# A macaron attention block on Trainium2: relative logits and their band stored with the four heads of a group interleaved

## The chip, the cores and the metric

The kernel runs on the 8 NeuronCores of one Trainium2 chip. Each core does half of one of four sequences, and no core waits for another. The metric is the device time of the slowest core in microseconds. The kernel is written instruction by instruction: each engine has its own list, and semaphores order the lists against each other.

## The reference

Four sequences of 512 tokens, 128 channels, all in float32. Half a feed-forward block is added, then attention, then half a feed-forward block again:

```
x = x + 0.5 * ffn(layernorm(x))      # gated experts, 8 of width 352, top 2, and a shared one
x = x + attention(layernorm(x))
x = x + 0.5 * ffn(layernorm(x))
```

The attention has 16 heads of 8 channels and a learned relative term, which reaches 99 tokens to each side:

```
used   = padded rel_emb                          # [H, 2L-1, 8]
logits = einsum('lbhd,hmd->lbhm', q_pos, used)   # one logit per query, head and distance
logits outside the reach  += -1e8
pos    = logits shifted so that column k - q of row q stands at key k
probs  = softmax(q k^T / sqrt(8) + pos);   out = probs v
```

What lies beyond the reach is masked away, so a tile of 128 queries needs only the keys within 100 tokens of it. The shift (row q of the relative logits moves q places) is what the changed code does.

## The kernel before, in words

**Work of a core.** A core has 256 query tokens in two query tiles of 128 (`QT` = 2; `qt` counts them), a halo of 100 more keys, and runs three feed-forward jobs: one for the tokens whose queries the relative term uses and the halo, one for its own tokens, and one after the attention for its own tokens. Most TensorE time goes to the three jobs (L950, L951, L954 up, L987 down).

**Relative logits.** A step `piece` makes the relative logits of two heads for one query tile: TensorE multiplies 128 queries by 200 columns for each (L1029), and ScalarE copies 2 x 199 of them out of PSUM into the tile `rl` (L870, places given by `piece_move`). There are 8 pieces per query tile, 16 in all. Of the 16 heads, `j` = h // 4 is the group and h % 4 the place in the group. The pieces of the first query tile run within the second feed-forward job, those of the second tile after it. `rl` is [128, 16 heads, 230]: 16 columns of -1e8, 199 logits, 15 columns of -1e8. GpSimd writes the padding once (L547, L548).

**The shift through HBM.** The queue of SyncE (SP) sends `rl` to the scratch tensor `rel_rows` (L490), once for heads 0 to 7 and once for heads 8 to 15 of each query tile, as soon as four pieces are copied. Row p is put at p * (ROW + 1), with ROW = 16 * 230. Reading back with a pitch of ROW then shifts every row by one column against the one before it. When both writes of a tile have landed (L493), eight loads (L500) bring the band back into the tile `band`, each for 16 queries (`GROUP`), 16 heads and the window of keys that these queries see: 215 columns for each load of the second query tile, 115 to 215 for those of the first. The ordered list of the queue is:

```
for qt in range(QT):
    for a in range(2):  wait for 4 pieces;  write 8 heads to rel_rows      # L488, L490
    wait until both writes have landed                                       # L493
    for a in range(8):  load 16 queries x 16 heads x window into the band    # L500
```

The copies of the second tile into `rl` also wait until the first tile's write has left it (L867). The band shares its memory with the weights w1 and w3, and is cleared to -1e8 before (`clear`).

**Scores.** The order of the head loop is written out in `head_steps`, four heads at a time. TensorE makes the dot products q k of a head (L1050, step `dot`). VectorE adds the head's row of the band to them and takes the row's maximum in one instruction (L723, step `score`), 228 keys a row in the first query tile and 328 in the second; the subtraction of the maximum goes to VectorE for even heads (L731) and GpSimd for odd ones (L561). TensorE transposes the result (L1063), ScalarE takes the exponential (L877), TensorE multiplies by v (L1085). Only the first score of each query tile waits for its eight loads. A dot product waits for the score four heads before it. Between the groups of the second query tile stand the steps that finish the first: the normalisation of its output (L737, L739 on VectorE, then a transpose on TensorE, L1099), the residual add (L745), the layer norm (L596, L602, L604, L527, L613) and its transpose (L927).

Of the kernel before, what the change touches and what calls it, by code (L numbers as in the profile page):

```python
# [6 lines left out]
ALU = mybir.AluOpType  # L7
# [5 lines left out]
P = 128  # L13
# [4 lines left out]
H, HD = 16, 8  # L18
# [67 lines left out]
QL = GROUP  # L86
QP = QL + NREL + QL - 1
ROW = H * QP
QS = P * (ROW + 1)
QW = NREL + GROUP  # L90

KEYS = [(max(0, qt * P - HALO), min(NK, (qt + 1) * P + HALO) - max(0, qt * P - HALO)) for qt in range(QT)]
# [225 lines left out]
def build_program(nc):  # L318
# [12 lines left out]
    with ExitStack() as ctx:  # L331
        def sb(name, shape, dt=F32):
            return ctx.enter_context(nc.sbuf_tensor(name, shape, dt))
# [10 lines left out]

        band = sb("band", [P, max(2 * WUP, BAND_AT[-1])])
        w1 = band[:, 0:WUP]; w3 = band[:, WUP:2 * WUP]
        skew = [band[:, BAND_AT[qt]:BAND_AT[qt + 1]].rearrange("p (h w) -> p h w", h=H) for qt in range(QT)]

        small = sb("small", [P, SMALL_AT[-1]])
        gate, part, bq, bk, tri = (small[:, c0:c1] for c0, c1 in zip(SMALL_AT, SMALL_AT[1:]))  # L350
# [28 lines left out]
        q_afar = sb("q_afar", [P, NJ, NQ], F32R); q = sb("q", [P, NJ, NQ], F32R); k = sb("k", [P, NJ, NK], F32R)  # L379
        v = sb("v", [P, 3, H, VW])  # L380

        rl = sb("rl", [P, H, QP])
        rel, rel_rest = (rl[:].rearrange("p h r -> p (h r)")[:, i * NJ * RW:(i + 1) * NJ * RW] for i in range(2))
        sc = [sb("sc0", [P, SC_RING[0], KEY_TILES[0] * P]),
              weight[:].rearrange("p e w -> p (e w)")[:, 0:SC_RING[1] * KEY_TILES[1] * P].rearrange("p (n k) -> p n k", n=SC_RING[1])]
        smax = sb("smax", [P, SMAX_RING]); orec = sb("orec", [P, H])
# [67 lines left out]

        def piece_move(m):
            qt, pair = divmod(m, PAIRS)
            heads = rl[:].rearrange("p (a b g) r -> p a g b r", b=2, g=4)
            return (heads[:, pair // 4, pair % 4, :, QL:QL + NREL],
                    bank[:, misc_bank("piece", m), 0:2 * RW].rearrange("p (t r) -> p t r", t=2)[:, :, 0:NREL])

        def score_slot(n):
# [7 lines left out]
        @block.sync  # L469
        def _(sp):  # L470
            tiles = x_d.rearrange("(t p) d -> p t d", p=P)
            sp.dma_start(x[:, HALO_TILE:NT, :], tiles[:, HALO_TILE:NT, :]).then_inc(s_x[0], 16)
            for i, (a, b) in enumerate(PARTS):
                if i == 3:
                    sp.dma_start(x[:, 0:HALO_TILE, :], tiles[:, 0:HALO_TILE, :]).then_inc(s_x[1], 16)
                c0, c1 = UNIT_AT[a], UNIT_AT[b]
                sp.dma_start(w1[:, c0:c1], w1_d[:, c0:c1]).then_inc(s_w[i], 16)  # L477
                sp.dma_start(w3[:, c0:c1], w3_d[:, c0:c1]).then_inc(s_w[i], 16)
                for n, (a2, b2) in enumerate(W2_PARTS):
                    if a2 == a:  # L480
                        sp.dma_start(w2[:, a2:b2, :], w2_d[:, a2:b2, :]).then_inc(s_w2[n], 16)
            sp.dma_start(rel, rel_d).then_inc(s_rel, 16)
            sp.dma_start(wide[:], wide_d).then_inc(s_wide, 16)

            sp.wait_ge(s_pad, 2)
            for qt in range(QT):
                for a in range(2):
                    sp.wait_ge(s_rl, qt * PAIRS + 4 * a + 4)  # L488
                    dst = bass.AP(scratch.tensor, scratch.offset + qt * QS + 8 * a * QP, [[ROW + 1, P], [1, 8 * QP]])
                    sp.dma_start(dst, rl[:, 8 * a:8 * a + 8, :].rearrange("p h r -> p (h r)")).then_inc(s_rw[qt][a], 16)  # L490
                sp.wait_ge(s_neg, len(CLEAR_AT))
                for written in s_rw[qt]:
                    sp.wait_ge(written, 16)  # L493
                for a in range(P // GROUP):
                    c0 = max(GROUP * a, WIN_AT[qt])
                    width = GROUP * a + QW - c0
                    src = bass.AP(scratch.tensor, scratch.offset + qt * QS + GROUP * a * (ROW + 1) + QL - 1 + c0 - GROUP * a,
                                  [[ROW, GROUP], [QP, H], [1, width]])
                    dst = skew[qt][GROUP * a:GROUP * (a + 1), :, c0 - WIN_AT[qt]:c0 - WIN_AT[qt] + width]
                    sp.dma_start(dst, src).then_inc(s_sk[qt], 16)  # L500
            for t in OWN:
                sp.wait_ge(s_add, len(ADDS) - len(OWN) + t + 1)
                sp.dma_start(out_d[t * P:(t + 1) * P, :], x[:, t, :]).then_inc(s_out, 16)
            sp.wait_ge(s_out, 16 * len(OWN))

        @block.gpsimd
        def _(pool):
            nc.gpsimd.memset(mhalf[:], -0.5).then_inc(s_half, 1)

            def fill(qt):  # L510
                k0, count = KEYS[qt]
                for c0, c1 in ((0, k0), (k0 + count, KEY_TILES[qt] * P)):
                    if c0 < c1:
                        nc.gpsimd.memset(sc[qt][:, :, c0:c1], NEG).then_inc(s_fill, 1)

            fill(0)

            nc.gpsimd.memset(v[:], 1.0).then_inc(s_ones, 1)
            def low_weights(i):
                c = slice(UNIT_AT[PARTS[i][0]], UNIT_AT[PARTS[i][1]])  # L520
                pool.wait_ge(s_whi[0], i + 1)
                nc.gpsimd.tensor_tensor(w1_lo[:, c], w1[:, c], w1_hi[:, c].bitcast(F32), ALU.subtract).then_inc(s_wlo[0], 1)

            def rsqrt(n):
                pool.wait_ge(s_ve, n + 1)
                nt = len(NORMS[n])
                nc.gpsimd.tensor_tensor(rstd[:, n, 0:nt], ve[:, n, 0:nt], mhalf[:, 0:nt], ALU.pow).then_inc(s_rstd, 1)  # L527

            def weigh(j, u):
                n, w, m = unit_number(j, u), WIDTH[j], ROWS[u]  # L530
                at = (weighed(n) - 1) % GC_RING
                if weighed(n) > GC_RING:

                    pool.wait_ge(s_y, weighing(weighed(n) - GC_RING) + 1)
                if len(UNITS[u]) > 1:
                    pool.wait_ge(s_joined, JOINS.index(("join", j, u)) + 1)
                else:
                    pool.wait_ge(s_weight, COMBS.index(("spread", j, UNITS[u][0][0])) + 1)
                pool.wait_ge(s_g, n + 1)
                nc.gpsimd.tensor_tensor(gc[0:m, at, 0:w], g[0:m, n % G_RING, 0:w], weight[0:m, UNITS[u][0][0], 0:w],  # L540
                                        ALU.mult).then_inc(s_gc, 1)

            def pad():


                pool.wait_ge(s_relr, 3)
                nc.gpsimd.memset(rl[:, :, 0:QL], NEG).then_inc(s_pad, 1)  # L547
                nc.gpsimd.memset(rl[:, :, QL + NREL:QP], NEG).then_inc(s_pad, 1)  # L548

            def clear(i):  # L550

                if i == 1:

                    for done in s_wlo:
                        pool.wait_ge(done, len(PARTS))
                nc.gpsimd.memset(band[:, CLEAR_AT[i][0]:CLEAR_AT[i][1]], NEG).then_inc(s_neg, 1)

            def low(n):
                pool.wait_ge(s_sc, n + 1)
                at = scored(n)  # L560
                nc.gpsimd.tensor_tensor(at, at, smax[:, n % SMAX_RING:n % SMAX_RING + 1].broadcast_to(at.shape),  # L561
                                        ALU.subtract).then_inc(s_low[1], 1)

            pool.wait_ge(s_half, 1)
            for kind, *i in STEPS:
                if kind == "rsqrt":
                    rsqrt(*i)
                    if i[0] == 3:

                        pool.wait_ge(s_wide, 16)  # L570
                        pool.wait_ge(s_add, len(JOBS[0]) + len(JOBS[1]))
                        nc.gpsimd.tensor_tensor(xb[:], x[:, 0:QT, :], bp.unsqueeze(1).broadcast_to([P, QT, D]),
                                                ALU.add).then_inc(s_xb, 1)
                        fill(1)
                if kind == "low_part":
                    low_weights(*i)
                if kind == "weigh":
                    weigh(*i)
                if kind == "pad":
                    pad()  # L580
                if kind == "clear":
                    clear(*i)
                if kind == "low" and i[0] % 2:
                    low(*i)

        @block.vector
        def _(dve):
# [126 lines left out]
            def score(n):  # L714
                qt, h = divmod(n, H)
                k0, count = KEYS[qt]
                if h == 0:
                    dve.wait_ge(s_sk[qt], 16 * (P // GROUP))
                    dve.wait_ge(s_fill, FILLS)
                if n >= min(SC_RING):  # L720
                    dve.wait_ge(s_t, n - min(SC_RING) + 1)
                dve.wait_ge(s_s, n + 1)
                nc.vector.tensor_tensor_reduce(scored(n), bank[:, DOT_BANK + n % ROWS_OF_HEADS, 0:count],  # L723
                                               skew[qt][:, h, :], 1.0, -3e38, ALU.add, ALU.max,
                                               smax[:, n % SMAX_RING:n % SMAX_RING + 1]).then_inc(s_sc, 1)

            def low(n):
# [439 lines left out]
```

## Time and profile before

| what | value |
|---|---|
| median of 3 runs | 199.38 us (199.36 to 200.68) |
| profiled execution, its time | 199.16 us |
| span of its slowest core (core 3) | 197.3 us |
| spans of the 8 cores | 193.6 to 197.3 us |
| TensorE (PE) busy | 166.7 us, 84% of the span |
| VectorE (DVE), ScalarE (ACT), GpSimd (POOL) busy | 87.6, 96.5, 86.7 us |
| DMA | 9361 packets, 13.55 MB |

The page and the answers are of core 3. A busy engine isn't necessarily what sets the end; the chain that ended last says what did. The time of the whole execution holds 1.9 us around the span.

### The profile page before, as it was taken

The numbers are of one execution on the slowest core, as the hardware profiler recorded it, in microseconds if no ns is written. First come the engines' busy times: TensorE is split into PE (matmuls) and PEld (weight loads), VectorE is DVE, ScalarE is ACT, GpSimd is POOL, SyncE is SP. The second block draws the span as 40 slices with busy tenths as digits, with TensorE's granted clock in tenths as the row PEclk, the third lists the DMA queues.
The fourth block names the chain that finished last, engine by engine and source line by source line (L and its number), as shares of the span: only waits on it lengthen the run. The fifth ranks groups of instructions, "written<-read, shape, count | busy, mean of one in ns | idle before, by whom it ended". The sixth has DMA issues, their size and how long they took to land.

```text
span 197.3 us, 3317 instructions; the slowest of 8 cores (193.6 to 197.3 us)
## 1 busy us (share of the span) xinstructions
PE 166.7 (84%) x1070; PEld 135.7 (69%) x1070; DVE 87.6 (44%) x285; ACT 96.5 (49%) x240; POOL 86.7 (44%) x117
## 2 busy tenths in 40 slices
PE   0396999999999999999899699019996789999993
PEld 0295988788887988879485455016765469899981
DVE  1428546648623554343324773036551037433330
ACT  3256457556453366778658455003352614554440
POOL 3283587584899284254220152015331010666560
PEclk9999699999999999999958979755596999999999
DMA  4999800000000000027399669930000000000000
GB/s 99 245 322 316 287 8 0 3 0 0 5 0 0 0 3 0 0 119 266 53 147 213 254 85 118 122 36 0 3 0 2 5 0 0 3 0 0 0 3 28
DMA packets 9361, 13.55 MB, mean 69 GB/s; under 512 B 1152, under 2 KB 7808, under 8 KB 9344
## 3 DMA queue, kind: packets, MB, share of 16 engines
q1 hardware_dynamic: 9056, 13.23, 29.3%
q8 instruction: 9, 0.15, 0.3%
q10 hardware_dynamic: 288, 0.11, 0.2%
q14 instruction: 8, 0.07, 0.1%
HBM read 9.44 MB, written 3.90 MB: 68 GB/s over the span
## 4 chain that ended last, share of the span: by engine, by line
PE 61%; DMA 17%; DVE 6%; ACT 5%; SPq 5%; issue 4%; POOL 1%; DVEq 0%; ACTq 0%; POOLq 0%
PE bank L987 16%; PE bank L950 10%; PE bank L951 9%; PE bank L954 9%; DMA band<-rel_rows 6%; DMA rel_rows<-rl 6%; DMA band<-w_in 4%; PE bank L1063 4%; PE bank L969 3%; PE bank L1085 2%; SPq L500 2%; PE bank L1029 2%; PE bank L1011 1%; PE bank L915 1%; SPq L477 1%
## 5 line engine op out<-in xcount | busy, mean ns | idle before, releaser
L540 POOL TENSOR_TENSOR g<-g,weight 128x256 f32<-128x256 f32 (+1 forms) x66 | 52.2, 812 | 44.2 <-DVE g L687 20.1
L950 PE MATMUL bank<-xhi,w_hi 128*128 128x256 f32 (+1 forms) x144 | 57.3, 398 | 3.0 <-DVE g L687 2.0
L687 DVE TENSOR_TENSOR g<-th,bank 128x256 f32<-128x256 f32 (+1 forms) x66 | 29.6, 453 | 46.3 <-ACT th L805 41.5
L805 ACT ACTIVATE th<-bank 128x256 f32<-128x256 f32 (+1 forms) x72 | 29.6, 411 | 40.4 <-PE bank L954 36.9
L987 PE MATMUL bank<-g,w 128*128 128x256 f32 (+1 forms) x144 | 46.8, 412 | 0.5 <-POOL g L540 0.4
L951 PE MATMUL bank<-xhi,w_lo 128*128 128x256 f32 (+1 forms) x144 | 44.1, 307 | 0.0
L954 PE MATMUL bank<-xlo,w_hi 128*128 128x256 f32 (+1 forms) x144 | 44.0, 306 | 0.0
L950 PEld LDWEIGHTS bank<-xhi,w_hi 128*128 128x128 f32 x144 | 28.1, 195 | 8.0 <-DVE g L687 2.5
L951 PEld LDWEIGHTS bank<-xhi,w_lo 128*128 128x128 f32 x144 | 28.2, 196 | 3.4 <-issue 0.2
L954 PEld LDWEIGHTS bank<-xlo,w_hi 128*128 128x128 f32 x144 | 28.1, 195 | 0.1
L877 ACT ACTIVATE g<-bank 128x256 f32<-128x256 f32 (+1 forms) x32 | 12.9, 436 | 25.5 <-PE bank L1063 24.9
L987 PEld LDWEIGHTS bank<-g,w 128*128 128x128 f32 x144 | 22.5, 189 | 2.4 <-POOL g L540 1.4
L561 POOL TENSOR_TENSOR weight<-weight,smax 128x328 f32<-128x328 f32 x8 | 6.5, 813 | 20.0 <-DVE smax L723 20.0
L1050 PE MATMUL bank<-k,q 32*128 32x228 f32 (+1 forms) x32 | 6.1, 466 | 10.3 <-DVE smax L723 10.3
L723 DVE CUSTOM_DVE_ANT_0 weight<-bank,band 128x328 f32<-128x328 f32 x16 | 7.4, 494 | 16.4 <-DMA band<-rel_rows 10.4
L527 POOL TENSOR_TENSOR rstd<-ve,mhalf 128x3 f32<-128x3 f32 (+2 forms) x6 | 4.2, 706 | 20.2 <-DVE ve L604 20.2
L1050 PEld LDWEIGHTS bank<-k,q 32*128 32x128 f32 x32 | 3.2, 219 | 13.1 <-issue 10.3
L561 POOL TENSOR_TENSOR sc<-sc,smax 128x228 f32<-128x228 f32 x8 | 4.8, 595 | 16.9 <-DVE smax L723 16.9
L969 PE MATMUL bank<-ident,spread 128*128 128x128 f32 x56 | 10.5, 283 | 0.0
L927 PE MATMUL bank<-ident,xn 128*128 128x128 f32 x7 | 2.0, 362 | 10.1 <-DVE xn L613 10.0
L1085 PE MATMUL bank<-g,v 128*32 128x128 f32 (+1 forms) x160 | 10.3, 331 | 0.2 <-ACT g L877 0.2
L779 ACT CAST w_hi<-band 128x384 fp32r<-128x384 f32 (+3 forms) x16 | 7.7, 505 | 4.9 <-DMA band<-w_in 4.9
(99 smaller groups left out, 232.2 us busy)
## 6 DMA issues: line engine op xcount, KB each, us to landing
rel_rows<-rl SPq DMA_DIRECT2D x4, 920.0 KB, 7.9
band<-rel_rows SPq DMA_DIRECT2D x9, 215.0 KB, 9.4
band<-w_in SPq DMA_DIRECT2D x10, 192.0 KB, 6.5
w<-w_in SPq DMA_DIRECT2D x2, 384.0 KB, 7.6
wide<-wide_in SPq DMA_DIRECT2D x1, 768.0 KB, 10.8
band<-w_in SPq DMA_DIRECT2D x2, 256.0 KB, 7.7
w<-w_in SPq DMA_DIRECT2D x1, 512.0 KB, 8.8
band<-w_in SPq DMA_DIRECT2D x2, 224.0 KB, 8.1
```

The source lines that it names most:

```text
L540: nc.gpsimd.tensor_tensor(gc[0:m, at, 0:w], g[0:m, n % G_RING, 0:w], weight[0:m, UNITS[u][0][0], 0:w], ALU.mult).then_inc(s_gc, 1)
L561: nc.gpsimd.tensor_tensor(at, at, smax[:, n % SMAX_RING:n % SMAX_RING + 1].broadcast_to(at.shape), ALU.subtract).then_inc(s_low[1], 1)
L687: nc.vector.tensor_tensor(to, th[0:m, n % TH_RING, 0:w], h3, ALU.mult).then_inc(s_g, 1)
L805: nc.scalar.activation(th[0:m, n % TH_RING, 0:w], bank[0:m, b1, c1:c1 + w], ACT.Silu).then_inc(s_th, 1)
L877: nc.scalar.activation(pT[:, n % PT_RING, 0:w], bank[:, TURN_BANK + n % 2, 0:w], ACT.Exp).then_inc(s_pT, 1)
L950: mm(out, hi_w[:, cols], hi_x, start=True, stop=False)
L951: mm(out, lo_w[:, cols], hi_x, start=False, stop=False)
L954: ins = mm(out, hi_w[:, cols], lo_x, start=False, stop=True)
L969: ins = nc.tensor.transpose(bank[:, b, i * P:(i + 1) * P], comb[:, i, e:e + 1].broadcast_to([P, P]), ident[:])
L987: mm(bank[:, Y_BANK, 0:w], w2[0:m, u, :], hidden, start=(u == 0), stop=(u == NU - 1)).then_inc(s_y, 1)
L1050: mm(bank[:, DOT_BANK + row, 0:count], q[r, j, qt * P:(qt + 1) * P], k[r, j, k0:k0 + count], start=True, stop=True).then_inc(s_s, 1)
L1085: ins = mm(bank[VW * row:VW * (row + 1), O_BANK[part], j * P:(j + 1) * P], v[0:m, kt, n % H, :], pT[0:m, n % PT_RING, kt * P:(kt + 1) * P] ...
```

## The change

Within each group of four heads the heads become the innermost dimension. `rl` turns from [128, 16, 230] into [128, 4, 230, 4], the band of a query tile from [128, 16 heads, keys] into [128, 4, keys, 4]. The pitch of a row in `rel_rows` becomes ROW + 4 for the write and stays ROW for the read, so that a row moves by four elements, one column of four heads. A load's innermost run is then 4 * window elements, and there are 4 of them per query in place of 16. ScalarE writes `rl` and VectorE reads the band with a step of four elements.

```diff
-QS = P * (ROW + 1)
+QS = P * (ROW + 4)
...
-        skew = [band[:, BAND_AT[qt]:BAND_AT[qt + 1]].rearrange("p (h w) -> p h w", h=H) for qt in range(QT)]
+        skew = [band[:, BAND_AT[qt]:BAND_AT[qt + 1]].rearrange("p (j w r) -> p j w r", j=NJ, r=4) for qt in range(QT)]
...
-        rl = sb("rl", [P, H, QP])
+        rl = sb("rl", [P, NJ, QP, 4])
...
         def piece_move(m):
             qt, pair = divmod(m, PAIRS)
-            heads = rl[:].rearrange("p (a b g) r -> p a g b r", b=2, g=4)
-            return (heads[:, pair // 4, pair % 4, :, QL:QL + NREL],
+            return (rl[:, 2 * (pair // 4):2 * (pair // 4) + 2, QL:QL + NREL, pair % 4],
...
-                    dst = bass.AP(scratch.tensor, scratch.offset + qt * QS + 8 * a * QP, [[ROW + 1, P], [1, 8 * QP]])
-                    sp.dma_start(dst, rl[:, 8 * a:8 * a + 8, :].rearrange("p h r -> p (h r)")).then_inc(s_rw[qt][a], 16)
+                    dst = bass.AP(scratch.tensor, scratch.offset + qt * QS + 8 * a * QP, [[ROW + 4, P], [1, 8 * QP]])
+                    sp.dma_start(dst, rl[:, 2 * a:2 * a + 2].rearrange("p j q r -> p (j q r)")).then_inc(s_rw[qt][a], 16)
...
-                    src = bass.AP(scratch.tensor, scratch.offset + qt * QS + GROUP * a * (ROW + 1) + QL - 1 + c0 - GROUP * a,
-                                  [[ROW, GROUP], [QP, H], [1, width]])
-                    dst = skew[qt][GROUP * a:GROUP * (a + 1), :, c0 - WIN_AT[qt]:c0 - WIN_AT[qt] + width]
-                    sp.dma_start(dst, src).then_inc(s_sk[qt], 16)
+                    src = bass.AP(scratch.tensor, scratch.offset + qt * QS + GROUP * a * (ROW + 4) + 4 * (QL - 1 + c0 - GROUP * a),
+                                  [[ROW, GROUP], [4 * QP, NJ], [1, 4 * width]])
+                    dst = skew[qt][GROUP * a:GROUP * (a + 1), :, c0 - WIN_AT[qt]:c0 - WIN_AT[qt] + width, :]
+                    sp.dma_start(dst.rearrange("p j w r -> p j (w r)"), src).then_inc(s_sk[qt], 16)
...
-                nc.gpsimd.memset(rl[:, :, 0:QL], NEG).then_inc(s_pad, 1)
-                nc.gpsimd.memset(rl[:, :, QL + NREL:QP], NEG).then_inc(s_pad, 1)
+                nc.gpsimd.memset(rl[:, :, 0:QL, :], NEG).then_inc(s_pad, 1)
+                nc.gpsimd.memset(rl[:, :, QL + NREL:QP, :], NEG).then_inc(s_pad, 1)
...
-                                               skew[qt][:, h, :], 1.0, -3e38, ALU.add, ALU.max,
+                                               skew[qt][:, h // 4, :, h % 4], 1.0, -3e38, ALU.add, ALU.max,
```

## Rows read from the trace of the kernel before

**Rows 1.** The page: span, DMA strip of 40 slices, and the chain that ended last.

```profile
span 197.3 us, 3317 instructions; the slowest of 8 cores (193.6 to 197.3 us)
...
DMA  4999800000000000027399669930000000000000
...
PE 61%; DMA 17%; DVE 6%; ACT 5%; SPq 5%; issue 4%; POOL 1%; DVEq 0%; ACTq 0%; POOLq 0%
PE bank L987 16%; PE bank L950 10%; PE bank L951 9%; PE bank L954 9%; DMA band<-rel_rows 6%; DMA rel_rows<-rl 6%; DMA band<-w_in 4%; PE bank L1063 4%; PE bank L969 3%; PE bank L1085 2%; SPq L500 2%; PE bank L1029 2%; PE bank L1011 1%; PE bank L915 1%; SPq L477 1%
```

**Rows 2.** The chain in order of time, 86 to 135: start us, us, what.

```profile
101.79 0.51 ACT rl L870
...
102.31 11.91 DMA rel_rows<-rl
...
114.30 0.55 SPq L500
...
118.70 12.82 DMA band<-rel_rows
```

**Rows 3.** Timeline, 131 to 167 us: start, us, instruction, idle before and its releaser.

```profile
131.55 0.50 DVE L723 CUSTOM_DVE_ANT_0 weight<-bank,band 128x328 f32<-128x328 f32 x1 [10.38 <-DMA band<-rel_rows]
...
132.20 2.10 PE L1050 MATMUL bank<-k,q 32*128 32x328 f32 x4 [8.73 <-DVE smax L723]
...
139.13 0.50 DVE L723 CUSTOM_DVE_ANT_0 weight<-bank,band 128x328 f32<-128x328 f32 x1 [2.94 <-PE bank L1050]
...
142.45 0.18 PEld L1099 LDWEIGHTS bank<-ident,g 128*128 128x128 f32 x1 [0.38 <-DVE g L739]
...
147.40 0.29 DVE L745 TENSOR_TENSOR x<-bank,xb 128x128 f32<-128x128 f32 x1
...
149.65 0.37 PE L927 MATMUL bank<-ident,xn 128*128 128x128 f32 x1 [1.94 <-DVE xn L613]
```

**Rows 4.** Line L490: ns min/median/max, first and last start; us to landing.

```profile
L490 SPq DMA_DIRECT2D rel_rows<-rl x4: 320/328/582, 86.6 to 102.3; - x4
...
DMA to landing us min/median/max: 4.5/7.9/11.9
```

**Rows 5.** Line L500, the band loads.

```profile
L500 SPq DMA_DIRECT2D band<-rel_rows x16: 551/592/630, 95.2 to 118.7; - x16
```

**Rows 6.** DMA queues from 118 to 128 us, GB/s in 40 slices of 0.25 us.

```profile
GB/s 189 100 110 96 103 110 124 193 117 107 96 120 103 107 148 210 107 96 103 96 107 107 196 107 114 110 96 107 107 169 148 103 107 107 103 110 144 182 100 103
DMA packets 1487, 1.22 MB, mean 122 GB/s; under 512 B 92, under 2 KB 1486, under 8 KB 1486
```

**Rows 7.** DMA queues from 96.5 to 100 us.

```profile
DMA packets 862, 0.44 MB, mean 125 GB/s; under 512 B 301, under 2 KB 862, under 8 KB 862
```

**Rows 8.** DMA queues from 2 to 4 us.

```profile
DMA packets 859, 0.39 MB, mean 194 GB/s; under 512 B 198, under 2 KB 856, under 8 KB 859
```

**Rows 9.** DMA queues from 3 to 22 us.

```profile
DMA packets 3539, 5.39 MB, mean 284 GB/s; under 512 B 506, under 2 KB 2634, under 8 KB 3539
```

**Rows 10.** DMA issues from 114 to 114.6 us: KB each, median us to landing.

```profile
band<-rel_rows SPq DMA_DIRECT2D x1, 215.0 KB, 4.5
```

**Rows 11.** Line L547, one of the two padding memsets.

```profile
L547 POOL MEMSET rl<- x1: 315/315/315, 56.8 to 56.8; 128x256 f32 x1
```

**Rows 12.** Tile `band`, 85 to 150 us: the scores of the first and second query tile.

```profile
L723 DVE CUSTOM_DVE_ANT_0 sc<-bank,band x16: 382/388/396, 111.7 to 120.5; 128x228 f32<-128x228 f32 x16
L723 DVE CUSTOM_DVE_ANT_0 weight<-bank,band x16: 490/494/499, 131.5 to 146.7; 128x328 f32<-128x328 f32 x16
```

**Rows 13.** ScalarE's groups from 80 to 91 us: the copies of pieces.

```profile
L870 ACT COPY rl<-bank 128x398 f32<-128x398 f32 x8 | 3.6, 497 | 1.2 <-PE bank L1029 1.2
```

**Rows 14.** Line L885, ScalarE copies of three lengths: ns min/median/max.

```profile
L885 ACT COPY oT<-bank x3: 266/461/586, 138.5 to 157.3; 128x512 f32<-128x512 f32 x1, 128x384 f32<-128x384 f32 x1, 128x128 f32<-128x128 f32 x1
```

**Rows 15.** Stretches: length, busy time (x instructions) by engine, PEclk, DMA share, GB/s.

```profile
80.00:91.00 11.00, 11.00 (x78) 9.00 (x77) 3.98 (x9) 8.95 (x24) 4.43 (x6) 1.00 0.23 88
...
131.50:139.00 7.50, 6.71 (x36) 4.11 (x36) 4.64 (x20) 2.48 (x5) 3.26 (x4) 0.50 0.00 0
```

More of the change, by code:

```diff
@@ L380, in build_program @@
         v = sb("v", [P, 3, H, VW])
-        rl = sb("rl", [P, H, QP])
-        rel, rel_rest = (rl[:].rearrange("p h r -> p (h r)")[:, i * NJ * RW:(i + 1) * NJ * RW] for i in range(2))
+        rl = sb("rl", [P, NJ, QP, 4])
+        rel, rel_rest = (rl[:].rearrange("p j q r -> p (j q r)")[:, i * NJ * RW:(i + 1) * NJ * RW] for i in range(2))
         sc = [sb("sc0", [P, SC_RING[0], KEY_TILES[0] * P]),
```

## The prediction

> **What bounds the kernel now.** I read the page first: its chain that ended last and the strip of DMA, full from slice 20 to 25 but for two, from 99 to 128 us [rows 1]. TensorE carries 61% of the chain, but DMA carries 17%, and two steps of that are this change's own: the load of the band (6%) and the write of the relative rows (6%). The page's sum doesn't say whether these steps wait for anything else, so the chain in order of time comes next [rows 2]. From 101.8 us on it holds nothing but DMA work: the write of the second query tile's rows lands at 114.22, eight loads are issued, the last at 118.70, and it lands 12.82 us later, at 131.52. VectorE's first score of the second query tile starts then. The timeline puts the price on it: VectorE had been idle for 10.38 us, TensorE for 8.73 [rows 3]. So every microsecond off the DMA chain counts in full until 10.4 us are gone, and every one added counts too.
>
> The chain begins earlier than row 101.8 suggests. The queue is served in order, and the write issued at 102.31 took 11.9 us where a write of the same size with the queue empty took 4.5 [rows 2, 4], because it stands behind the first tile's band loads (issued from 95.2 on [rows 5]). The loads of both tiles, 1.39 MB (windows of 115 to 215 columns) and 1.76 MB (eight of 215), so lie on the path.
>
> **What limits those loads.** This decides the case, so I compared four stretches. At 118 to 128 us the queue moves 122 GB/s in 1487 packets, 149 a us of some 820 B each; its floor is 96 to 110 GB/s with a bump about every 1.8 us, which is the time of one of the eight transfers [rows 6]. At 96.5 to 100 us, where the first tile's narrow windows are loaded, packets are 510 B on average, and the pace is 125 GB/s: 862 packets in 3.5 us, 246 a us [rows 7]. At 2 to 4 us 859 packets of some 450 B pass, 430 a us, 194 GB/s [rows 8]; weight loads of 1.5 KB packets reach 284 GB/s [rows 9]. A fixed cost for each packet would hold the packet rate and let bytes grow; here the band loads keep the bytes (122 and 125 GB/s) and let the packet rate differ by 1.65. And the queue has shown almost three times the packet rate. The landings agree: the first 215 KB load of the second tile lands 4.5 us after 114.30, so at 118.8 [rows 10]; the last lands at 131.52, seven loads in 12.7 us, 1.82 us or 121 GB/s each. What band loads have and the weight loads lack is a destination of 16 partitions. I read this as a limit in bytes on writes into so few partitions. Longer runs don't touch it.
>
> The Trainium skill has a rule for this (SBUF — State Buffer, Door 1: The DMA port swizzle): a DMA's bandwidth depends on how many of 16 ports its partitions reach, four neighbours sharing one. Estimate from that page: 16 partitions in a row reach 4 of 16 ports, 109 GB/s of 435, so 16.2 us for 1.76 MB before and after alike. By that rule, the trace agrees with its floor of 96 to 110 GB/s.
>
> **The change part by part.**
> 1. *Band loads.* 16 loads as before, same bytes, 64 runs each (second tile: 3440 B) in place of 256 (860 B). Pace: taken as unchanged, 0. Bounds: the bumps lift the mean from about 107 to 122 GB/s; without them 1.76 MB take 16.4 us in place of 14.4 and 1.39 MB take 13.0 in place of 11.4, +3.6 in all; with twice the bump (137 GB/s) it is 12.8 and 10.1, -2.9 [rows 6]. I take 0 because nothing in the rows ties the bumps to run length.
> 2. *Issue.* A load of 256 runs holds the queue's engine for 0.59 us, a write of 128 rows for 0.33 [rows 4, 5]. Seven of each eight issues hide under transfers that take three times as long. The first doesn't: -0.26 in each tile, -0.5 in all. Bounds 0 and -1.2 (both first issues gone).
> 3. *Row writes.* Still one run of 7360 B per partition and transfer; only the pitch moves by 12 B. 0.
> 4. *Padding memsets.* 256 and 240 elements as before, now in runs of 64 and 60. GpSimd runs them at 57 us, 29 us ahead of the first write [rows 4, 11]. 0.
> 5. *Score reads.* VectorE now reads the band with a step of 16 B. Its duration grows 1.06 ns per element (388 ns for 228, 494 ns for 328 [rows 12]). No row of the trace has an operand of this size with such a step. Bounds: 0, or each element taking two turns, +0.24 us and +0.35 us a score. I take 0: the nearest rows are those of the score itself, whose other operand and result are just as large and come at full pace. It is the weakest step, priced as the first rival.
> 6. *Row copies.* ScalarE now writes `rl` with a step of 16 B: 497 ns for 398 elements [rows 13]; at 0.83 ns per element (266 ns for 128, 586 for 512 [rows 14]) two turns each would add 0.33 us. Bounds 0 and that; I take 0. Of the 16 copies, the first eight gate the first tile's chain; the last eight end in a write that would be queued behind band loads anyway.
>
> Sum: -0.5 us. The profiled execution took 199.16 us (span 197.3, and 1.9 around it), which the sum turns into 198.7; the median of the three runs lies 0.2 above it, at 199.38, so the forecast is 198.9 us.
>
> **The rivals.**
> *A: the step of 16 B halves VectorE's read (slower).* The first tile's 16 scores grow by 3.9 us and vanish in the wait of 10.38. The second tile's don't. Its first four, from 131.55, must be done before TensorE's transposes go on: +1.4. The next four fall in VectorE's idle 2.94 us at 139.13. The scores from 139.13 stand ahead of the normalisation for which TensorE's transpose at 142.45 waits: +1.4 less 0.2 of gap. The last four stand ahead of the residual add at 147.40 whose layer norm TensorE awaits at 149.65 with 1.94 us idle: +1.4 [rows 3]. Together +4.0: 202.9 us. Should ScalarE's copies grow too, the 2.6 us of eight copies meet 2.05 us of idle ScalarE between 80 and 91 us [rows 15]; what is left, 0.6 to 2.6, delays the write that starts the chain: 203.5 to 205.5. Twelve scores are on the path, so it outweighs the gain once a score costs 0.06 us more and passes 1% at 0.22. For it: 16 B separate every read. Against it: the engine asks for only one element a turn.
> The Trainium skill (Advanced Engine Details and Errata, SBUF Cachelines) speaks for A: a line holds 16 bytes, at least two accesses to it are needed for full speed, a new line at each costs. No run here shows it yet.
>
> *B: packets cost after all (faster).* If the loads went at the weights' 284 GB/s, the first tile's would take 4.9 us in place of 11.4 and the second's 6.2 in place of 14.4; 14.7 us saved, of which the wait gives 10.4 at most, since the first tile's scores run till 121 [rows 12]. 188.5 to 189; TensorE, at 0.50 of its clock (1.2 GHz) from 131.5 to 139 after its idleness [rows 15], could give another 2. For it: these loads have the smallest packets of the long transfers. Against: the same bytes at two packet sizes, and packet rates far above these [rows 6 to 8].
>
> *C: the change doesn't do what it says:* runs cut up again, or step costs too small to see: within 0.5 us of 199.4. Counted with the forecast.
>
> **How the numbers follow.** This kernel's measurement can tell about 1%, 2 us, from no change. Forecast with C 0.49 (196.0 to 201.5 by parts 1 and 2; 0.07 of it faster, 0.38 same, 0.04 slower), A 0.38 (200.3 with the first term alone to 205.5; 0.04 same, 0.34 slower), B 0.13 (faster). Faster 0.20, same 0.42, slower 0.38. The range leaves out B and the top of A: 196.0 to 204.5. The forecast's own range is 196.0 to 201.5.
>
> **What would show it.** Step 1: some 64 packets a load of 3.4 KB in place of 256, GB/s near 120 still, first landing near 118.5 and the last near 131. Step 2: issues near 0.3 us. Steps 5 and 6: the two forms of the score at 388 and 494 ns and the copy at 497; A shows at 630 and 840 and 830. Two things would prove me wrong: a band stage at over 150 GB/s, or a score over 0.6 us.

## The result and the profile after

The changed kernel takes 202.63 us (median of 20 runs) against 199.78 us for the kernel before on the same chips (20 runs). The ratio is 1.0098, 95% interval 1.0067 to 1.0130, over the runs counted as undisturbed; it leaves out the changed kernel's six longest, 203.30 to 203.84 us, whose cores show no lower clock than those of the others, so it is rather too low. The medians of all runs are 1.4% or 2.9 us apart, and a repetition (e4 below) gives 1.7%. So the change makes the kernel slower by 1 to 1.7%, 2 to 3.4 us, where I had forecast 198.9 us, half a microsecond less than before.

The page after is of core 2 (the slowest). Its strip of DMA and its chain answer to [rows 1]:

```profile
span 199.4 us, 3317 instructions; the slowest of 8 cores (196.0 to 199.4 us)
...
DMA  4899900000000000035599589700000000000000
...
PE 59%; DMA 14%; DVE 7%; ACT 6%; issue 5%; SPq 5%; POOL 1%; DVEq 0%; ACTq 0%; POOLq 0%
```

DMA's share of the chain falls from 17% to 14%, VectorE's and ScalarE's rise by 1% each. The chain in order of time, 80 to 140 us, against [rows 2]:

```profile
104.08 0.94 ACT rl L869
105.04 8.93 DMA rel_rows<-rl
...
118.45 11.66 DMA band<-rel_rows
```

The last copy ends 2.7 us later than before, and still the last band load lands at 130.11 in place of 131.52, because it waits less in the queue and the loads go faster. Their pace, against [rows 6, 7, 10] (118 to 128 us, 96.5 to 100 us, and the load issued at 114):

```profile
GB/s 124 83 124 110 165 138 138 138 96 124 83 179 193 96 138 83 151 96 138 193 124 124 83 138 96 138 206 96 124 96 124 96 151 193 96 124 110 110 110 151
DMA packets 462, 1.27 MB, mean 127 GB/s; under 512 B 93, under 2 KB 93, under 8 KB 462
```

```profile
DMA packets 273, 0.49 MB, mean 140 GB/s; under 512 B 47, under 2 KB 111, under 8 KB 273
```

```profile
band<-rel_rows SPq DMA_DIRECT2D x1, 215.0 KB, 4.3
```

Packets are a third in number, so the runs are as long as the code says. The first load lands at 118.4, the last at 130.11: seven in 11.7 us, 1.67 us each in place of 1.82, 131 GB/s in place of 121. That is 8% on these two cores. The medians over all eight cores are 12.0 us in place of 12.5 for the seven, 128 GB/s in place of 123, so only 4% from packets four times as long. The first tile gains more: from the issue of its first load to the landing of its last there are 13.4 us in place of 14.2 (medians again). The issues against [rows 4, 5]:

```profile
L499 SPq DMA_DIRECT2D band<-rel_rows x16: 551/594/628, 95.7 to 118.4; - x16
L489 SPq DMA_DIRECT2D rel_rows<-rl x4: 319/328/336, 87.4 to 105.0; - x4
```

An issue of 64 runs takes 594 ns, as one of 256 did. Now the engines: the scores against [rows 12], then the copy against [rows 13].

```profile
L722 DVE CUSTOM_DVE_ANT_0 sc<-bank,band x16: 540/560/582, 113.6 to 124.5; 128x228 f32<-128x228 f32 x16
L722 DVE CUSTOM_DVE_ANT_0 weight<-bank,band x16: 716/736/760, 130.1 to 149.0; 128x328 f32<-128x328 f32 x16
```

```profile
L869 ACT COPY rl<-bank x16: 837/907/934, 81.3 to 104.1; 128x398 f32<-128x398 f32 x16
```

Scores take 560 and 736 ns in place of 388 and 494, copies 907 in place of 497. The timeline from 128 to 168 us shows what that does, against [rows 3]:

```profile
130.14 0.72 DVE L722 CUSTOM_DVE_ANT_0 weight<-bank,band 128x328 f32<-128x328 f32 x1 [4.78 <-DMA band<-rel_rows]
...
131.02 1.19 PE L1049 MATMUL bank<-k,q 32*128 32x328 f32 x2 [3.48 <-DVE smax L722]
...
138.65 0.74 DVE L722 CUSTOM_DVE_ANT_0 weight<-bank,band 128x328 f32<-128x328 f32 x1 [1.96 <-PE bank L1049]
...
142.53 0.47 PE L1098 MATMUL bank<-ident,g 128*128 128x128 f32 x1 [0.50 <-DVE g L738]
...
152.15 0.30 PE L926 MATMUL bank<-ident,xn 128*128 128x128 f32 x1 [2.95 <-DVE xn L612]
```

The wait for the band has shrunk from 10.38 to 4.78 us, which looks like a gain of 5.6; but most of that is the first tile's scores ending later. From the second tile's first score to TensorE's transpose of x (L926) it now takes 22.0 us in place of 18.1, and TensorE waits 2.95 us there in place of 1.94.

The cores end at different times, so I compare marks on all eight. The table gives medians over the eight cores of one profiled execution each (a median of differences is not the difference of the medians): landing of the first tile's second row write, landing of the last band load, the time between, and the time from there to the core's end, with its range.

| kernel | row write | last load | between | from there to the end |
|---|---|---|---|---|
| before | 94.1 | 131.4 | 36.6 | 63.6 (63.4 to 66.0) |
| after | 94.6 | 129.8 | 35.1 | 67.4 (67.3 to 69.3) |
| e1, step in the score read | 94.4 | 131.2 | 36.9 | 67.4 (66.8 to 69.4) |
| e2, step in the copy | 95.0 | 132.6 | 37.2 | 65.7 (63.5 to 66.3) |
| e3, long runs | 93.4 | 128.2 | 35.0 | 65.9 (63.4 to 66.2) |
| e4, the change again | 94.7 | 129.2 | 34.8 | 68.5 (67.3 to 69.4) |
| e8, pairs of heads | 94.6 | 130.6 | 36.2 | 65.7 (63.5 to 66.2) |
| e7, GROUP = 32 | 94.8 | 125.4 | 30.4 | 64.0 (63.2 to 66.1) |
| e9, GROUP = 32 again | 95.3 | 126.6 | 31.0 | 65.3 (63.2 to 66.2) |
| e10, GROUP = 32, other order | 95.2 | 125.2 | 30.1 | 64.2 (62.7 to 66.1) |
| e11, the change, GROUP = 32 | 95.0 | 123.5 | 28.1 | 68.9 (67.2 to 71.4) |
| e12, pairs, GROUP = 32, other order | 95.2 | 124.2 | 29.1 | 63.5 (61.8 to 66.1) |

The change saves 1.6 us between row write and last load, and loses 3.9 behind it. In the last column most cores lie in one of two clusters, 2 us or so apart (63.5 and 66 without the step, 67.4 and 69.3 with it); a few lie between them, as in e2 and e4. The clusters go with TensorE's clock: cores of the kernel before in the upper one spend 15 us at the lower granted level behind the last load, those in the lower one 6 to 7 (21.5 and 11 to 13 in the changed kernel).

### The profile page after: what moved, and what is told of

Read it like the earlier page. It is cut to its first block, busy times and chain, and to the rows that moved or that the text cites. A ratio compares the mean times of both kernels' runs of the same rounds, so it can differ in the third digit from the quotient of the medians.

```text
span 199.4 us, 3317 instructions; the slowest of 8 cores (196.0 to 199.4 us)
## 1 busy us (share of the span) xinstructions
PE 169.7 (85%) x1070; PEld 136.2 (68%) x1070; DVE 94.0 (47%) x285; ACT 101.4 (51%) x240; POOL 86.6 (43%) x117
## 4 chain that ended last, share of the span: by engine, by line
PE 59%; DMA 14%; DVE 7%; ACT 6%; issue 5%; SPq 5%; POOL 1%; DVEq 0%; ACTq 0%; POOLq 0%
PE bank L986 16%; PE bank L949 10%; PE bank L950 9%; PE bank L953 9%; DMA band<-rel_rows 6%; DMA rel_rows<-rl 4%; DMA band<-w_in 4%; PE bank L1062 3%; PE bank L968 3%; ACT rl L869 2%; SPq L499 2%; PE bank L1084 2%; DVE weight L722 2%; PE bank L1028 2%; PE bank L1049 1%
## 5 line engine op out<-in xcount | busy, mean ns | idle before, releaser
L949 PEld LDWEIGHTS bank<-xhi,w_hi 128*128 128x128 f32 x144 | 28.1, 195 | 8.3 <-DVE g L686 2.3
L722 DVE CUSTOM_DVE_ANT_0 weight<-bank,band 128x328 f32<-128x328 f32 x16 | 11.2, 737 | 10.9 <-PE bank L1049 6.1
L869 ACT COPY rl<-bank 128x398 f32<-128x398 f32 x16 | 12.3, 898 | 0.9 <-PE bank L1028 0.8
L1049 PE MATMUL bank<-k,q 32*128 32x228 f32 (+1 forms) x32 | 7.6, 489 | 5.8 <-DVE smax L722 5.6
L926 PE MATMUL bank<-ident,xn 128*128 128x128 f32 x7 | 1.9, 351 | 11.1 <-DVE xn L612 11.0
L1084 PE MATMUL bank<-g,v 128*32 128x128 f32 (+1 forms) x160 | 10.9, 352 | 0.0
```

What stands on the lines that cost most here:

```text
L869: nc.scalar.copy(*piece_move(m)).then_inc(s_rl, 1)
L949: mm(out, hi_w[:, cols], hi_x, start=True, stop=False)
L1084: ins = mm(bank[VW * row:VW * (row + 1), O_BANK[part], j * P:(j + 1) * P], v[0:m, kt, n % H, :], pT[0:m, n % PT_RING, kt * P:(kt + 1) * P] ...
```

## The experiments

**e1 to e4: the change in three parts, and whole.** e1, the read alone:

```diff
-                                               skew[qt][:, h, :], 1.0, -3e38, ALU.add, ALU.max,
+                                               band[:, BAND_AT[qt]:BAND_AT[qt + 1]].rearrange("p (j w r) -> p j w r", j=H // 4, r=4)[:, h // 4, :, h % 4], 1.0, -3e38, ...
```

> The kernel before with one thing changed: VectorE reads the band with a step of 16 B, while the copies into rl, the writes and the loads stay as before. The scores so add other columns than they should. Theory 1 (the engines pay for the step of 16 B per element, and twelve scores of the second query tile lie on the path): a score at some 740 and 560 ns in place of 494 and 388, and 12 x 0.24 = 2.9 us, +2.5 to +3.3 us. Theory 2 (the reads are paid for in VectorE's idle time, and the loss of the whole change comes from the slower copies): the same durations, but under +0.7 us.

Measured: ratio 1.0194 (1.0166 to 1.0221), +3.9 us. The marks are those of before up to the last load (131.2), and 67.4 us behind it in place of 63.6. Theory 2 falls. It is more than the 12 x 0.24 = 2.9 us of theory 1, and the interval begins at its upper end of 3.3 us. In its profile, core 1:

```profile
L723 DVE CUSTOM_DVE_ANT_0 weight<-bank,band x16: 709/740/750, 132.7 to 151.6; 128x328 f32<-128x328 f32 x16
```

The rest goes with TensorE's clock, as far as one can see: behind the last load the cores of e1 spend 12 to 22 us at the lower level, those of the kernel before 6 to 15. Two cores 0, both in the lower cluster, the kernel before and then the changed one, in stretches from the last landing on (length, busy time by engine, granted clock, DMA share, GB/s):

```profile
132.20:138.20 6.00, 5.20 (x24) 3.62 (x24) 4.65 (x20) 1.17 (x3) 3.26 (x4) 0.50 0.00 0
138.20:150.00 11.80, 8.68 (x104) 6.15 (x102) 6.53 (x28) 5.29 (x13) 3.82 (x5) 1.00 0.01 2
150.00:155.00 5.00, 3.53 (x55) 2.24 (x55) 0.22 (x2) 3.77 (x8) 0.00 (x0) 1.00 0.02 5
```

```profile
129.70:136.90 7.20, 5.92 (x24) 3.62 (x25) 6.54 (x20) 1.46 (x3) 3.27 (x4) 0.53 0.00 0
136.90:150.00 13.10, 7.96 (x99) 5.68 (x98) 8.39 (x27) 4.74 (x12) 3.82 (x6) 1.00 0.00 1
150.00:155.00 5.00, 4.56 (x49) 3.16 (x47) 0.29 (x1) 3.51 (x7) 0.00 (x0) 0.66 0.02 7
```

In the changed kernel VectorE is busier (8.39 us in place of 6.53 in the second stretch), TensorE works 8.0 of 13.1 us in place of 8.7 of 11.8, and at 150 us its clock falls once more to the lower level (0.66 is a mix of 0.5 and 1), which the kernel before doesn't see on this core.

e2, the copy alone (`rl` as [128, 4, 230, 4], `piece_move` and memsets as in the change, pitch and loads as before):

> The kernel before with one thing changed: ScalarE writes rl with a step of 16 B, while row writes, loads and score reads stay as before, so the relative logits land in other columns. Theory 1 (the first eight copies start the chain of transfers, the last eight are hidden behind band loads in the queue): copies at some 900 ns, the second row write 0.7 us later, and +0.7 to +1.2 us. Theory 2 (the slower copies carry the loss of the whole change): +2.5 us or more.

Measured: 1.0094 (1.0059 to 1.0130), +1.9 us, between the two theories. The row write lands 0.9 us later, the last load 1.2. That much is theory 1, though one execution's mark moves by itself: over the kernels with GROUP = 16 the row write lands at 93.4 to 94.6 where the copies take some 500 ns, and at 94.6 to 95.9 where they take 900. The other 0.7 us is in the last column, where more cores fall in the upper cluster, and one execution doesn't settle whether that is chance. Core 3 of its profile:

```profile
L869 ACT COPY rl<-bank x16: 837/914/939, 83.3 to 105.9; 128x398 f32<-128x398 f32 x16
```

e3, the transfers alone (lines of its edit against the changed kernel; `piece_move`, the memsets and the write's source go back too, the pitch and the loads stay):

```diff
-        rl = sb("rl", [P, NJ, QP, 4])
+        rl = sb("rl", [P, H, QP])
...
-                                               skew[qt][:, h // 4, :, h % 4], 1.0, ...
+                                               band[:, BAND_AT[qt]:BAND_AT[qt + 1]].rearrange("p (h w) -> p h w", h=H)[:, h, :], 1.0, ...
```

> The kernel before with one thing changed: the transfers. Pitch ROW + 4 and 64 runs a load in place of 256, while ScalarE writes rl and VectorE reads the band without a step, so the scores add other columns than they should. Theory 1 (long runs make a band load some 8% shorter, and the chain of transfers is on the path): a load every 1.72 us in place of 1.87, the last landing 2 us earlier, and -1.5 to -2.5 us. Theory 2 (the loads are held by bytes into 16 partitions alone, as I predicted; the earlier landing after the change comes from something else): within 0.5 us of before.

Measured: 0.9950 (0.9917 to 0.9983), -1.0 us, between the two theories. The last load lands 3.2 us earlier by the medians and 2.6 by the means; 0.7 of it is there already at the row write, which the edit doesn't touch, and 1.7 to 1.9 between the two marks are the runs'. So by the marks theory 2, my forecast's step, falls: the loads do gain, the second tile's seven by 0.7 us (11.8 in place of 12.5). The whole kernel gains less than theory 1 said. In the profiled execution six of eight cores lie in the upper cluster, which would explain it, but one execution doesn't show that for all runs. Stretch 116 to 126 us of its core 1:

```profile
DMA packets 493, 1.38 MB, mean 138 GB/s; under 512 B 95, under 2 KB 95, under 8 KB 492
```

e4, the changed kernel again:

> The changed kernel as it is, beside its three parts on one chip. Theory 1 (the parts add up): +1.5 to +2.5 us, and the sum of the three parts within 0.7 us of it. Theory 2 (the parts interact: what one takes another hides): the sum is off by more than 1 us.

Measured: 1.0172 (1.0130 to 1.0214), +3.4 us, above theory 1's +1.5 to +2.5 and above the interval of the first measurement (1.0067 to 1.0130), but near its medians (1.0143). The table shows where it differs: between the marks it is as fast as the first, and the tail is 1 us longer. The parts add up to +1.94, +0.94 and -0.50 = +2.38%, 1.3 us more than the whole, as theory 2 has it. But the intervals of the four together allow about 0.7%, 1.4 us, so that the parts simply add is not excluded.

**e5 and e6: how the step itself costs.** The kernel before, with both engines' step at 8 and at 32 B (two and eight heads interleaved for the engines alone). Each ran once, 200.76 and 203.71 us, so only the durations are used.

> The kernel before with both engine steps at 8 B: rl and the band are read and written as pairs of heads interleaved, while the transfers stay as before, so the scores add other columns than they should. Theory 1 (what costs is that every element lies in a new 16 B): with two elements in each 16 B, score and copy at 494, 388 and 497 ns as without a step. Theory 2 (any step costs in proportion, or by a fixed turn per element): score at some 600 ns and more, copy at 700 and more.

Its scores, then its copies:

```profile
L723 DVE CUSTOM_DVE_ANT_0 weight<-bank,band x16: 490/494/500, 132.9 to 148.2; 128x328 f32<-128x328 f32 x16
```

```profile
L870 ACT COPY rl<-bank x16: 493/521/557, 82.3 to 102.8; 128x398 f32<-128x398 f32 x16
```

> The kernel before with both engine steps at 32 B: groups of eight heads interleaved for the engines, transfers as before; the scores add other columns than they should. Theory 1 (one element in each 16 B is the worst there is): score and copy as at 16 B, 737, 555 and 905 ns, within 3%. Theory 2 (the cost grows with the distance): score over 850 ns, copy over 1050 ns.

The same two of the 32 B step:

```profile
L722 DVE CUSTOM_DVE_ANT_0 weight<-bank,band x16: 723/738/756, 134.5 to 151.5; 128x328 f32<-128x328 f32 x16
```

```profile
L869 ACT COPY rl<-bank x16: 869/936/982, 81.4 to 105.5; 128x398 f32<-128x398 f32 x16
```

A score takes 494 ns with no step and with 8 B, 736 to 740 with 16 B, 738 with 32 B. The copy takes 497, 521, 907 and 936. Theory 1 holds in both, but for 24 ns of the copy at 8 B and its 936 ns at 32 B, 3.4% above the 905 that theory 1 had named. This is the behaviour that the Trainium skill states (Advanced Engine Details and Errata, SBUF Cachelines); the trace agrees with it, with 0.7 ns more per element for the read at 16 B and 1.0 for the write.

**e7 and e9: wider groups.** The test of the limit in bytes: GROUP = 32 on the kernel before.

```diff
-GROUP = 16
+GROUP = 32
```

> The kernel before with GROUP = 32: four band loads per query tile into 32 partitions each in place of eight into 16, runs as short as before (up to 924 B), 7% more bytes because the windows are 16 columns wider. Theory 1 (the pace is held by bytes into few partitions): some 200 GB/s or more, the first tile's loads in 7 us in place of 11.4, the second's in 9 in place of 14.4, the wait of 10 us before the second tile's scores all but gone, -8 to -11 us. Theory 2 (the pace is held per packet): some 122 GB/s as before, and +2 us for the added bytes.

Measured: 0.9770 (0.9710 to 0.9830), and 0.9707 (0.9658 to 0.9756) when repeated as e9: -4.6 and -5.9 us. From 115 to 124 us on core 7:

```profile
DMA packets 1830, 1.65 MB, mean 183 GB/s; under 512 B 60, under 2 KB 1829, under 8 KB 1829
...
q1 hardware_dynamic: 1829, 1.63, 94.2%
```

Packets of up to 924 B, 203 a us, where those of 860 B passed at 149 [rows 6]. So 149 packets a us was no limit. GROUP = 32 also halves the number of loads, which leaves a rival: a fixed time for each load. The landings (medians over the cores) put a second-tile load of 215 KB at 1.79 us and one of 462 KB at 2.47, which could also be read as some 1.2 us a load and 370 GB/s (an estimate from these two). By it a load of 147 or 163 KB would take 1.6 us. In the first tile of the kernel before these land 1.27 and 1.31 us behind the one ahead of them, 118 to 128 GB/s. So the rival falls, and the number of partitions is what is left. The landings show less than theory 1 wanted: 30.4 us between the marks in place of 36.6, with VectorE's wait down to 6.0 us, not gone. The loads go at one and a half times the pace, not twice, and the row writes have grown by 14% (QP = 262).

> GROUP = 32 on the kernel before once more, as the yardstick of the next three on one chip. Theory 1: -4 to -5.5 us against before, as in the first run. Theory 2 (that run was lucky in its clocks): under -3 us.

Measured, as given above: -5.9 us. Theory 2 falls; the gain is a little above theory 1's.

**e10: the order of the loads** (0, 2, 1, 3, on e7).

> GROUP = 32 on the kernel before, with the four loads of a tile in the order 0, 2, 1, 3, so that loads that follow each other go to different halves of the partitions. Theory 1 (the bumps in the pace come from two loads that write to partitions of different ports at once, and partitions 32 apart share them while those 64 apart don't): 1 to 2 us less between the second row write and the last band load than e9, and -0.5 to -2 us against it. Theory 2 (any two loads overlap alike): within 0.5 us of e9.

Measured: 0.9719 (0.9669 to 0.9769) beside e9's 0.9707. Between the marks 30.1 us in place of e9's 31.0, just under theory 1's 1 to 2 us; the end agrees with theory 2 in its number, but each interval is 1 us to either side. The order's worth stays open.

**e11: the whole change with GROUP = 32.**

> The whole change (four heads interleaved) with GROUP = 32. Theory 1 (the engines' step costs what it costs whatever the transfers do, 4 us behind the last band load and some 1 us ahead of the first, and the first tile's longer scores now end near the last band load): 4 to 6 us slower than e9, so about as long as before or up to 1.5 us longer. Theory 2 (with the transfers less in the way the steps matter less): under 3 us slower than e9.

Measured: 0.9832 (0.9783 to 0.9882), 1.3% or 2.5 us slower than e9. The last load lands 3.1 us earlier than in e9 (28.1 us between the marks), and the tail behind it is 68.9 us in place of 65.3. Theory 2 holds here in its number. The long runs save 2.8 us between the marks here, where they saved 1.6 with GROUP = 16: the second tile's last three loads take 6.6 us in place of 7.4, 215 GB/s in place of 191. VectorE's wait for the second tile's band has vanished from its list of waits, so there transfers no longer set the start of the second tile's scores; what is left ahead of them on VectorE is the first tile's scores, which the step has made longer.

**e8 and e12: two heads in place of four.** Lines of e8's edit against the changed kernel; the pitch becomes ROW + 2, and the score reads with a step of two. e12 is e8 with GROUP = 32 and e10's order of the loads.

```diff
-        skew = [... .rearrange("p (j w r) -> p j w r", j=NJ, r=4) for qt in range(QT)]
+        skew = [... .rearrange("p (j w r) -> p j w r", j=2 * NJ, r=2) for qt in range(QT)]
...
-        rl = sb("rl", [P, NJ, QP, 4])
+        rl = sb("rl", [P, 2 * NJ, QP, 2])
...
-            return (rl[:, 2 * (pair // 4):2 * (pair // 4) + 2, QL:QL + NREL, pair % 4],
+            heads = rl[:].rearrange("p (a b g) q r -> p a g b q r", b=2, g=2)
+            return (heads[:, pair // 4, pair % 4 // 2, :, QL:QL + NREL, pair % 2],
...
-                                  [[ROW, GROUP], [4 * QP, NJ], [1, 4 * width]])
+                                  [[ROW, GROUP], [2 * QP, 2 * NJ], [1, 2 * width]])
```

> The change with two heads interleaved in place of four: step 8 B for both engines, runs twice as long (1720 B), the output as it must be. Theory 1 (two elements in each 16 B are free, and long runs save a part of each load): scores and copies as before the change, half of the 1.6 us that the runs of four heads save between the row write and the last band load, so -0.5 to -1 us against before. Theory 2 (a step of 8 B costs too): +0.5 to +2 us.

Measured: 0.9992 (0.9961 to 1.0023): no difference. Scores stay at 494 and 390 ns, copies take 522, and 36.2 us lie between the marks. Theory 2's cost isn't there, theory 1's half microsecond is no more than the interval.

> Two heads interleaved (step 8 B), GROUP = 32 and the order 0, 2, 1, 3: the output as it must be. Theory 1 (step 8 B free, longer runs and wider groups both shorten the loads): 0 to 1 us faster than e10. Theory 2 (once the loads spread over more partitions their run length no longer shows): within 0.4 us of e10.

Measured: 0.9634 (0.9587 to 0.9681), -7.4 us, the fastest of all, 193.43 us, 0.85% (1.7 us) under e10. Core 1, first the chain from 95 to 132 us, then the pace from 115 to 123:

```profile
102.78 10.12 DMA rel_rows<-rl
...
114.83 11.04 DMA band<-rel_rows
125.90 0.04 DVE weight L723
```

```profile
DMA packets 990, 1.74 MB, mean 218 GB/s; under 512 B 48, under 2 KB 990, under 8 KB 990
```

e10, which has the same order and runs half as long, from 115 to 124 us on core 5:

```profile
DMA packets 1916, 1.74 MB, mean 194 GB/s; under 512 B 47, under 2 KB 1915, under 8 KB 1915
```

218 GB/s in place of 194; from landing to landing, as medians over the cores, 215 in place of 205. 1.7 us is more than theory 1's 0 to 1, and the intervals of e10 and e12 overlap, so it is likely and not proved; the gain over the kernel before is.

## Why the prediction was wrong

- **What bounds the kernel: right.** The chain of row writes and band loads is on the path. e3, e7 and e12 move the last load by 3, 6 and 7 us, and the end by 1.0, 4.6 and 7.4.
- **A limit in bytes for 16 partitions: right, too strict.** e7 raises the pace by half by the partitions alone. By the ports of the Trainium skill (SBUF — State Buffer, Door 1: The DMA port swizzle) 32 neighbouring partitions reach twice as many; the trace agrees in direction, with 183 GB/s against 122. But "longer runs don't touch it" (step 1, taken as 0) was wrong: 123 became 128 GB/s in the second tile (medians), -1.6 us between the marks for both tiles, inside the bound of -2.9. I had seen the bumps at the passage from one load to the next and took 0 for want of a row.
- **Step 2, -0.5: wrong.** The issue takes 594 ns for 64 runs, 592 for 256. I had read the difference between the two kinds of transfer as one of run count; it isn't.
- **Steps 3 and 4: nothing to be seen,** as said.
- **Step 5, taken as 0, is the step that failed.** A score costs 0.24 us and 0.17 us more, and e1 alone is +3.9 us. Its 0.74 us is beyond the 0.6 us that the prediction gives as a sign of being wrong. My nearest row was the score without a step, which can't say anything of the step; the range had both ends, and I chose the wrong one. Rival A had the mechanism, the places and the sum (+4.0), yet that the sum fits is luck, by two errors that cancel: 0.35 us a score was too much (12 x 0.24 is 2.9), and the loss behind it, which goes with TensorE's clock, wasn't in it.
- **Step 6, taken as 0: wrong too,** +0.41 us a copy, some 1 us on the chain of transfers by e2, where my bound was 0.33 a copy.
- **The sum.** By the marks -1.6 for the runs, +3.9 for the reads and about +1 for the copies give +3.3; by the ends of e1 to e3 it is +4.7. The whole is +3.4 in e4 and +2.0 to +2.9 in the first measurement. So the sign and the largest term are settled, and the sizes of the two small ones are not. The time of 202.63 us lies in the range of 196.0 to 204.5, in the part that rival A's 0.38 had put there; the likeliest case, with its sign, was the wrong one.

## What to carry to other kernels

A layout that makes a transfer's runs longer by interleaving puts a step into every engine access of the same data; count those accesses on the critical path before the transfer, and keep at least two elements in each 16 B. When a transfer of short runs is slow, find out first whether its bytes or its packets are the limit (same bytes a second at two packet sizes says bytes), and if it writes to few partitions, widen the partitions before you lengthen the runs: here that was worth 5 us, and 7 with pairs on top. A step that no row prices should be measured, or priced from both sides and kept out of the "nothing" column.

## What the runs showed of the hardware

- float32 in SBUF with a step of 16 or 32 B: a VectorE read goes from 1.06 to 1.76 ns an element (736 and 560 ns for 328 and 228), a ScalarE write of 398 elements from 497 to 907 and 936 ns. With 8 B they take 494 and 521.
- Band loads from landing to landing, medians over the cores: into 16 partitions each 123 GB/s with runs of 860 B and 128 with 3440 B; into 32 partitions 191 with runs of up to 924 B and 215 with four times that; in the order 0, 2, 1, 3 205 with 924 B and 215 with 1848 B.
- An issue of 64 or 256 runs holds the queue's engine for the same 0.59 us.
- One kernel's cores differ by 2 us behind the same mark, and it goes with whether TensorE's clock is at the lower level for 6 or for 15 us there. Gains of under 1%, like those of e3 and e8, can be blurred by it.
